# Attention and gated-MLP layer: smaller output-projection blocks, earlier last QKV blocks, MLP weights turned by DMA

## What was changed

Chunk indices count from 0, so the "second and third chunk" are 1 and 2. The output projection of chunk 1 (made during chunk 2) went in two pieces of two blocks after steps 7 and 11; it goes in four pieces of one block after steps 2, 5, 8 and 11. That of chunk 2 (made during chunk 3) went after steps 6 and 10 and goes after 6, 9, 12 and 15. That of chunk 0 stays. The QKV blocks 14 and 15 move from steps 2 and 6 of chunk 2 to steps 9 and 21 of chunk 1. The three W entries leave the plan: six DMA transposes on the sync queue, started behind the third pass of chunk 3, write the turned weights, and VectorE scales the up half in place after M. The first quantisation pieces of chunks 2 and 3 still follow the last O on VectorE.

```diff
-O_STEP = [(14, 17), (7, 11), (6, 10)]
+O_STEP = [(14, 17), (2, 5, 8, 11), (6, 9, 12, 15)]
+O_BLOCKS = [2, 1, 1]
-Q_STEP = {(1, 1): 12, (1, 5): 13, (2, 2): 14, (2, 6): 15}
+Q_STEP = {(1, 1): 12, (1, 5): 13, (1, 9): 14, (1, 21): 15}
+O_BEFORE = [sum(len(t) for t in O_STEP[:c]) for c in range(NCH)]
...
-        if c == NCH - 1 and n in (first[c] + 53, first[c] + 55, first[c] + 57):
-            plan.append(("W", (n - first[c] - 53) // 2))
...
                     if i == 0 and c:
-                        sp.wait_ge(o_psum, 2 * c)
+                        sp.wait_ge(o_psum, O_BEFORE[c])
...
+                    if (c, i) == (NCH - 1, 2):
+                        sp.wait_ge(w_quant, NPIECE)
+                        sp.wait_ge(v_ready, NCH)
+                        for m in (2, 3, 0, 1):
+                            cols = slice(F * m, F * (m + 1))
+                            sp.dma_start_transpose(wguT[:, cols].rearrange("p (k t) -> p k t", t=128),
+                                                   wq[:, cols]).then_inc(up_turned if m >= 2 else w_turned, 16)
+                        for dt in range(2):
+                            sp.dma_start_transpose(wpT[:, :, 128 * dt:128 * (dt + 1)],
+                                                   wq[:, F * (4 + dt):F * (5 + dt)]).then_inc(w_turned, 16)
...
                     elif e[0] == "O":
...
-                        if half:
+                        if k == len(O_STEP[c]) - 1:
...
                     elif e[0] == "M":
                         scale_h(pair(SLOT[e])[:, 0, 0:128])
-                    elif e[0] == "W":
-                        u = e[1]
-                        dve.wait_ge(w_turned, u + 1)
-                        src = pair16(SLOT[e])
...
+                        dve.wait_ge(up_turned, 2 * 16)
+                        up = wguT[:, 2 * F:4 * F]
+                        nc.vector.tensor_scalar(up, up, hscale[:, 0:1], None, ALU.mult).then_inc(w_turned_out, 1)
...
                     elif kind == "O":
-                        out_projection(e[1], pair(SLOT[e]), (2 * e[2], 2 * e[2] + 1))
+                        out_projection(e[1], pair(SLOT[e]), range(O_BLOCKS[e[1]] * e[2], O_BLOCKS[e[1]] * (e[2] + 1)))
...
-                    elif kind == "W":
-                        u = e[1]
-                        pe.wait_ge(w_quant, NPIECE)
-                        dst = pair16(SLOT[e])
-                        for k in range(16):
...
-                            ins = nc.tensor.transpose(dst[:, 128 * k:128 * (k + 1)], wq[:, col:col + 128], identb[:, :])
-                        ins.then_inc(w_turned, 1)
...
-                pe.wait_ge(w_turned_out, 3)
+                pe.wait_ge(w_turned_out, 1)
+                pe.wait_ge(w_turned, 4 * 16)
```

More of the change, by code:

```diff
@@ L141, in layer_kernel @@
         wT = qkv[:, :].bitcast(bf16)
-        wguT = wT[:, 0:2 * 2 * F].rearrange("p (a h) -> p a h", a=2)
+        wguT = wT[:, 0:2 * 2 * F]
         wpT = wT[:, 4 * F:4 * F + (F // 128) * C].rearrange("p (h c) -> p h c", c=C)
@@ L249, in layer_kernel @@
         w_quant = sem("w_quant")
-        w_turned, w_turned_out = sem("w_turned"), sem("w_turned_out")
+        up_turned, w_turned, w_turned_out = sem("up_turned"), sem("w_turned"), sem("w_turned_out")
         rm_scores, rm_done = sem("rm_scores"), sem("rm_done")
@@ L275, in layer_kernel @@
         users = []
-        t_no = o_no = w_no = 0
+        t_no = o_no = 0
         BY_ACT = [("T", 0, UNITS[j]) for j in (1, 3)]
@@ L295, in layer_kernel @@
                 users.append((e, (maxima_out, 1)))
-            elif e[0] == "W":
-                w_no += 1
-                users.append((e, (w_turned_out, w_no)))
         SLOT = {u: k % 3 for k, (u, _) in enumerate(users)}
@@ L981, in prepare_and_attend @@
                     elif e[0] == "O":
-                        _, c, half = e
+                        _, c, k = e
                         dve.wait_ge(xbo_ready, c + 1)
[L984 to L987, removed]
+                        dve.wait_ge(o_psum, O_BEFORE[c] + k + 1)
+                        m = O_BLOCKS[c]
+                        b0 = BPC * c + m * k
+                        rows = x[:, b0:b0 + m, :]
+                        nc.vector.tensor_tensor(rows, pair(SLOT[e])[:, 0, 0:m * C].rearrange("p (n c) -> p n c", c=C), rows,
                                                 ALU.add).then_inc(o_out, 1)
-                        if half:
+                        if k == len(O_STEP[c]) - 1:
                             if c == 1:
@@ L1039, in gate_and_finish @@
                     if n == O_TILE + 1:
-                        dve.wait_ge(o_psum, 2 * (NCH - 1) + 1)
+                        dve.wait_ge(o_psum, O_BEFORE[NCH - 1] + 1)
                         rows = x[:, BPC * (NCH - 1):NBLK, :]
@@ L1185, in project_and_attend @@
                     kind = e[0]
-                    if kind in "TOWMQ":
+                    if kind in "TOMQ":
                         if FREED[e]:
@@ L1301, in gate_up @@
                             for part in (xh, xl):
-                                ins = mm(pp[:, 2 * (n % 2) + half, :], wguT[:, a, F * half + 128 * ht:F * half + 128 * (ht + 1)],
+                                ins = mm(pp[:, 2 * (n % 2) + half, :], wguT[:, 128 * (2 * (F // 128 * half + ht) + a):128 * (2 * (F // 128 * half + ht) + a + 1)],
                                          part[:, a, CH * c:CH * (c + 1)], start=k == 0, stop=k == 3)
@@ L1317, in down @@
                         pe.wait_ge(acc_out, RATIO * NCH)
-                        pe.wait_ge(o_out, 2 * (NCH - 1) + 1)
+                        pe.wait_ge(o_out, O_BEFORE[NCH - 1] + 1)
                     elif ht == 0:
```

## What the kernel has to compute

```python
# T = 2048 rows, C = 256, 16 heads of 16, 4 key/value groups
xn = layernorm(x)
q, k, v = xn@Wq + bq, xn@Wk + bk, xn@Wv + bv
q, k = rope(alpha * 4 * q/(|q| + 1e-6)), rope(k/(|k| + 1e-6))
y = softmax(causal(q @ k.T / 4)) @ v          # per head, each k and v shared by 4 heads
attn = y @ Wo + bo
gate, up = split(xn @ ternary(w_gate_up).T)   # weights quantised in groups of 64, bf16, 1024 each
h = silu(gate) * up
out = x + attn + rms_norm(h) @ ternary(w_proj).T
```

## Where the time went without the edit

| | before |
|---|---|
| median of 3 runs | 420.58 us |
| the profiled execution | 419.13 us |
| its span | 417.4 us |
| PE busy | 377.6 us (90%) |
| ACT busy | 334.2 us (80%) |
| DVE busy | 277.4 us (66%) |
| POOL busy | 138.5 us (33%) |
| ACT idle before the exponentials of L633 | 16.6 us |
| PE clock granted | 1.00 of full in nearly all of the span |

### Its profile

One profiled execution on the slowest core, in us unless ns is written; L12 is line 12 of the kernel. 1 busy time (PEld: TensorE's weight loads), 2 busy tenths in 40 slices (PEclk: granted clock), 3 DMA queues, 4 the chain that ended last, 5 costly groups with the idle time before them and its releaser, 6 DMA issues.

```text
span 417.4 us, 7494 instructions
## 1 busy us (share of the span) xinstructions
PE 377.6 (90%) x2866; PEld 151.6 (36%) x2866; DVE 277.4 (66%) x582; ACT 334.2 (80%) x428; POOL 138.5 (33%) x194
## 2 busy tenths in 40 slices
PE   5888877999999998989999899899899799999995
PEld 5566224223222321211222211212133466666664
DVE  5789998996234079994032999995423956666764
ACT  2486895997899889999998999999997466656570
POOL 5830475242220223041400702402003354555450
PEclk9999999999999999999999999999999999999999
DMA  7500011000460001138000102110000000101011
GB/s 171 158 2 0 3 52 52 1 2 0 102 127 26 2 0 39 39 82 147 0 27 2 50 27 75 40 63 2 27 2 25 0 2 2 52 2 51 2 51 55
DMA packets 27947, 16.26 MB, mean 39 GB/s; under 512 B 18561, under 2 KB 25348, under 8 KB 27908
## 3 DMA queue, kind: packets, MB, share of 16 engines
q1 hardware_dynamic: 27456, 15.47, 14.2%
q10 hardware_dynamic: 452, 0.28, 0.2%
HBM read 6.30 MB, written 2.10 MB: 20 GB/s over the span
## 4 chain that ended last, share of the span: by engine, by line
PE 38%; ACT 33%; issue 13%; DVE 9%; POOL 3%; SPq 2%; DMA 1%; ACTq 0%; DVEq 0%
ACT probs L633 32%; PE pp L1302 12%; PE pp L1245 8%; PE pp L1310 6%; PE pp L1224 5%; POOL probs L510 3%; PE pp L1155 3%; PE pp L1095 2%; DMA x<-in_L_attn_x_dram 1%; SPq L383 1%; DVE yden L875 1%; PE pp L1283 1%; PE pp L1265 1%; DVE stacks L1055 1%; PE pp L1123 0%
## 5 line engine op out<-in xcount | busy, mean ns | idle before, releaser
L633 ACT ACTIVATE probs<-pp 128x1024 f32<-128x1024 f32 x272 | 252.4, 1134 | 16.6 <-PE pp L1224 16.5
L1245 PE MATMUL pp<-probs,vst 128*32 128x512 f32 (+3 forms) x1280 | 146.3, 539 | 8.6 <-POOL probs L510 8.5
L510 POOL TENSOR_SCALAR_AFFINE_SELECT probs<-probs 128x256 f32<-128x256 f32 (+1 forms) x112 | 56.5, 522 | 217.3 <-ACT probs L633 215.4
L1224 PE MATMUL pp<-stacks 64*128 64x512 f16 (+3 forms) x640 | 97.7, 351 | 13.9 <-ACT probs L633 4.8
L1224 PEld LDWEIGHTS pp<-stacks 64*128 64x128 f16 x640 | 24.6, 93 | 135.5 <-ACT probs L633 114.1
L539 POOL TENSOR_TENSOR probs<-probs 128x512 f32<-128x512 f32 x27 | 40.9, 1513 | 37.2 <-ACT probs L656 37.2
L1302 PE MATMUL pp<-xh,qkv 128*128 128x512 f16 x128 | 48.5, 379 | 0.0
L1302 PE MATMUL pp<-xl,qkv 128*128 128x512 f16 x128 | 48.5, 379 | 0.0
L1245 PEld LDWEIGHTS pp<-probs,vst 128*32 128x32 f32 x1280 | 27.0, 108 | 54.8 <-issue 37.9
L647 ACT ACTIVATE probs<-pp 128x512 f32<-128x512 f32 x32 | 19.1, 597 | 33.7 <-PE pp L1302 33.5
L1050 DVE TENSOR_TENSOR probs<-probs,pp 128x512 f32<-128x512 f32 x32 | 21.9, 685 | 20.3 <-ACT probs L647 17.4
(11 more groups left out here) (154 smaller groups left out, 372.9 us busy)
## 6 DMA issues: line engine op xcount, KB each, us to landing
x<-in_L_attn_x_dram SPq DMA_DIRECT2D x4, 512.0 KB, 5.1
w<-in_L_ffn_w_gate_up_dram SPq DMA_DIRECT2D x8, 256.0 KB, 2.7
ynum<-yraw SPq DMA_DIRECT2D x16, 128.0 KB, 2.7
yden<-yraw SPq DMA_DIRECT2D x16, 128.0 KB, 2.9
out_dram<-x SPq DMA_DIRECT2D x3, 512.0 KB, 3.0
w<-in_L_ffn_w_proj_dram SPq DMA_DIRECT2D x4, 256.0 KB, 2.7
wqkv<-in_L_attn_Wq_dram SPq DMA_DIRECT2D x1, 256.0 KB, 4.3
wo<-in_L_attn_Wo_dram SPq DMA_DIRECT2D x1, 256.0 KB, 5.4
```

The lines of the kernel that those rows point to most:

```text
L510: nc.gpsimd.affine_select(out=d, in_=d, compare_op=ALU.is_ge, fill=0.0, base=0, pattern=[[0, d.shape[1]], [1, BLK]], channel_multiplier=-1 ...
L633: nc.scalar.activation(probs_v[:, n % PRING, 2 * p:2 * p + 2, :], pair(SLOT[("S", n, p)])[:, :, :], ACT.Exp, scale=exp_scale).then_inc(pro ...
L1224: ins = mm(pair(SLOT[u])[:, j, col:col + CH - q0], kst[rows, i, BLK * s:BLK * (s + 1)], qst[rows, c % 2, RATIO // 2 * i + p, q0:CH], start ...
L1245: ins = mm(acc(i)[32 * r:32 * r + 32, q0:CH], vst[:, s, i, :], probs_v[:, n % PRING, bank, col:col + CH - q0], start=s == 0, stop=n == LAS ...
```

## Timing with the edit

The edit cost 1.5% of the run time.

| | before | after |
|---|---|---|
| time, median | 420.87 us (4 runs) | 426.56 us (4 runs, 425.01 to 427.45) |
| ratio, with 95% interval | | 1.0146 (1.0116 to 1.0176) |
| the profiled execution; its span | 419.13; 417.4 us | 426.98; 425.1 us |
| mean granted clock of TensorE in the profiled execution | 0.998 | 0.982 |
| ACT idle before its exponentials | 16.6 us | 19.8 us |

The kernel is 1.5% slower, outside the range that was given. First the timeline of DVE in the changed kernel around the start of chunk 2 (start, duration, operation, idle time before it and what ended it), which answers to rows 1.

A forecast was written before the change was run, and what follows sets the result against it. The prediction took ScalarE and TensorE together to bound the attention. Its terms, 6.1 + 0.5 - 3.8 - 1.3 = +1.5 us, gave a forecast of 422.1 us, range 419.0 to 425.0 us.

The forecast's parts named there:

- the price of the early projection: Chunk 1's output projection in single blocks from step 2 of chunk 2: forecast at +3.6 us net.
- ScalarE's wait: After step 2 of chunk 2, ScalarE runs dry while TensorE waits for chunk 1's divided output: about 6.1 us.
- the three other single blocks: Chunk 1's later projection blocks, placed during chunk 2: 0.2 us of ScalarE wait each, 0.6 us.
- old waits given back: ScalarE's 1.56 us waits at the two two-block projections in chunk 2, expected to go: 3.1 us.
- the moved QKV blocks: Two Q blocks moved from chunk 2 to chunk 1: a swap, about 0.5 us lost at chunk 1's diagonal steps.
- chunk 2's single blocks: Chunk 2's projection during chunk 3, in single blocks that three steps between them nearly absorb: -1.3 us.
- the turned weights: Three weight turns leave the attention for DMA transposes off the path: at most 0.60 us each, about 1.3 us saved in all.
- The stall: After step 2 of chunk 2, TensorE stands still 6.35 us until chunk 1's divided output is ready.
- The gain of single blocks: Chunks 2 and 3: 5.2 us of ScalarE waits go, 1.4 us stay at seven single blocks; 3.8 us come back.

## Looking back

### Why the kernel got slower, and where the prediction went wrong

The main cause: the first output projection of chunk 1 was put after step 2 of chunk 2, ahead of its own input. TensorE takes its matmuls in the order of the plan, and the input comes 8.2 us after chunk 1's last product with the values (a copy, a DMA, a reciprocal of 3.35 us and a product). TensorE stood idle for 6.40 us, its clock fell to the lower level in that time, and ScalarE, which has only the exponentials of one step ahead of it, waited 7.79 us. With chunk 1's projection alone put back to two pieces after steps 7 and 11, the kernel took 418.93 us instead of 426.56 us. With this projection alone changed in the kernel before, it took 428.53 us against 420.63 us. With single blocks kept, but after steps 6, 8, 10 and 11, it took 419.19 us.

The forecast was +1.5 us, and +5.7 us was measured between the medians. The step that failed is the price of the early projection. By the forecast's own terms it was 6.1 us of ScalarE's wait and 0.6 us at the three other single blocks, against 3.1 us of old waits given back: +3.6 us. Measured, it is 426.56 - 418.93 = +7.6 us. All the rest was forecast at -2.1 us (+0.5 for the moved QKV blocks, -1.3 for chunk 2's single blocks, -1.3 for the turned weights) and came to -1.7 us.

Point by point:

- **The stall was foreseen, and its idle time was right.** 6.35 us of idle TensorE were forecast and 6.40 us measured. The Trainium skill, "PSUM — Partial Sum Buffer", section "Engine vs sequencer instructions", says that matmuls start and complete in program order; the trace agrees, as no scores of the next step started in those 6.40 us.
- **The fall of the clock was missing from the sum.** The prediction took the durations behind the stall at full clock. The granted clock was 0.50 from 134 us and full again near 140 us, and the first block took 2.05 us instead of the 1.10 us it takes at full clock. ScalarE's wait was therefore 7.79 us, not 6.1 us; with 52 transposes keeping TensorE busy during the same wait it was 6.64 us. The 34 exponentials from shortly ahead of chunk 2 to the wait behind the last of these projections took 40.93 us, and 39.51 us with the transposes: the fallen clock is 1.4 us. The Trainium skill, "TensorE: Matmul & The Clock Gate", section "What's actually happening", says that "the default state is throttled, and activity releases the throttle"; the trace agrees, since the clock came back only after TensorE had worked again, and stayed at 1.00 where the transposes filled the gap.
- **ScalarE's waits were set too low at full clock too.** The wait at the stall was put at 6.1 us; it was 6.64 us with the clock kept at full, 0.5 us more. The gain of single blocks was put at 3.8 us, by counting all 5.2 us of ScalarE's waits at the two-block pieces and leaving 0.2 us for each of the seven single blocks that don't stall, 1.4 us. With the clock kept at full the three behind the stall left 0.18 + 0.21 + 0.66 = 1.05 us, and the four of chunk 2's projection, in the changed kernel, 0.30 + 0.18 + 0.21 + 0.66 = 1.35 us: 2.4 us, 1.0 us more. From the end of chunk 1's projection to the end of chunk 2's the changed kernel was 0.7 us shorter, not 1.3 us. The last block of a row leaves 0.66 us of wait each time, in both chunks.
- **These terms add up.** The stretches of the attention that the change touches grew by 6.4 - 0.7 - 1.7 = +4.0 us in the traces, 2.5 us more than the forecast. That is 1.4 us for the clock, 0.5 us for the wait at the stall and 1.0 us for those at the single blocks, less 0.4 us that the turned weights gave beyond the 1.3 us forecast. Two smaller things cancel: the moved QKV blocks cost about 0.4 us less than allowed, and the stretch of the stall grew by 0.4 us that its single waits do not show.
- **The QKV blocks cost less than allowed, and the turned weights were right in size.** 0.5 us of loss had been allowed for the QKV blocks. Moving them alone gave 420.49 us against 420.63 us (ratio 0.9966 to 1.0015, which does not exclude 0.5 us); in the trace the stretch up to chunk 1's last projection was 0.4 us shorter (66.2 against 66.6 us), of which 0.5 us is a wait at the projection that fell from 1.52 to 1.04 us. So the move itself costs about 0.1 us. Turning the weights by DMA alone gave 418.83 us against 420.63 us, and in the trace the attention ends 1.55 us earlier; 1.3 us had been forecast. The six transposes were issued from 301.80 to 311.25 us, landed within 5.1 us each, and the MLP began at 323.8 us; they are off the path.
- **The remaining 2 us.** The medians differ by 5.7 us and the work of the change explains 4.0 us. The rest goes with stretches of lowered clock at waits that both kernels have: in the profiled execution after, at 72 us (the QKV matmuls there take 2.92 us instead of 1.56 us) and at 338 us (the MLP takes 102.7 us instead of 100.5 us), in neither place in the one before. Other executions of the kernel before must have had some such falls, as its mean clock ran from 0.985 to 0.999 in 42 executions, with 423.16 us at 0.985 and 417.75 us at 0.999. The changed kernel had 0.981 to 0.986 in all four of its executions. Its stall, about 6 us at half clock in 425 us, lowers the mean by 0.007 to 0.008, so without it these four would be near 0.989 to 0.994. That is where the changed kernel was when its first projection of chunk 1 came late enough not to wait: 0.989 to 0.994 in ten executions with two pieces after steps 7 and 11, and 0.989 to 0.995 in twelve with single blocks after steps 6, 8, 10 and 11. None of these reached 0.997, as 13 of the 42 of the kernel before did. So the rest of the change may bring more of the other falls; but with the stall filled the mean was 0.993 to 0.998, as high as before, so neither this nor why it would is shown. With the stall filled the loss against the kernel before was 2.9 us, which fits 4.0 - 1.4 = 2.6 us from the traces.

Without the early projection the rest of the change is a gain of 1.7 us between the medians (ratio 0.9969, 0.9945 to 0.9993). By the traces it comes from the turned weights (1.55 us) and the single blocks of chunk 2's projection (0.7 us).

### What to carry to other kernels

Before work is moved earlier on an engine that runs in order, find the time at which its input is ready in the trace and count how many steps later that is; here the input came 8.2 us, over four steps, after the last product, and the new place was one step after it. Price an idle TensorE with the clock that it comes back at, not only with the idle time: 6.4 us of wait cost a further 1.4 us. Splitting a piece of work in two gives back only what the slack of the steps between absorbs: three steps apart gained 0.7 us in chunk 2's projection, one or two steps apart nothing in chunk 1's.

### What the runs showed of the hardware

- The granted clock fell within an idle time of 4.77 us (the kernel with only this projection changed) as within one of 6.40 us, and in both it was full again near 140 us, which is after TensorE had worked for some 5.6 us in the first and 3.5 us in the second. The shorter stall thus had the longer stretch of slow matmuls behind it, and cost no less: its stretch grew by 7.2 us, that of the longer one by 6.95 us (each against the same kernel without the early projection).
- 52 transposes of 128x128 f32 in 5.89 us, 0.11 us each, kept the clock at 1.00 through the same wait.
- The clock also fell behind much shorter waits (2.14 us ahead of the last output projection) in some traces and not in others: those eight matmuls took 3.25, 3.66 and 3.13 us in the traces of three of the kernels, the changed one first, and 2.32 us in those of the five others, the kernel before among them. Single executions of one kernel differed by over 5 us in step with their mean clock (417.75 us at 0.999, 423.16 us at 0.985).
- A DMA transpose of 128x1024 bf16 within the chip's own memory landed in 3.2 to 5.1 us beside a full attention, and no stretch of ScalarE's exponentials showed it.
